# The forgetting attention's main loop: when maxima are computed, and the place of one block's transfers in the queue

## The diff under test

The targets of `due` are replaced by four hand-set ones, and the third block's maxima (block 2) are sent ahead of `stack_round1` on the SyncE queue; the fourth block's remain behind it.

```diff
-    LEAD, DELAY, AHEAD = 34, 3, 4
+    LEAD, DELAY = 34, 3
...
     def plan_due(self):
 
-        targets = [(-1, self.LEAD)]
-        for b in range(1, self.BLOCKS):
-            r, g, s = self.block(b)
-            n = r * self.STEPS + (2 * GT if g else 0) + s * GT * (g + 1) - self.AHEAD
-            targets.append((n, max(targets[-1][1], self.turns[b] + 1)))
+        ready = [(6, 2), (13, 3), (29, 6), (37, 7)]
+        targets = [(-1, self.LEAD)] + [(n, self.turns[b] + 1) for n, b in ready]
         targets.append((self.ROUNDS * self.STEPS, targets[-1][1]))
...
-            for b in range(2):
+            for b in range(3):
                 forget.send_maxima(sp, b)
             forget.stack_round1(sp)
-            for b in range(2, 4):
-                forget.send_maxima(sp, b)
+            forget.send_maxima(sp, 3)
             for dst, src in loads5:
                 load(sp, "w5_loaded", dst, src)
             for b in range(4, forget.BLOCKS):
```

## The computation

```python
q, k, v = (x @ W).reshape(b, n, 16, 8) ...       # 16 heads of 8
log_f = log_sigmoid(x @ Wf)
c = cumsum(log_f, axis=-1)
scores = q @ k.T * scale + c[..., :, None] - c[..., None, :]
attn = softmax(where(causal, scores, NEG))
out = (attn @ v) @ Wo
```

## Where the time went without the edit

| what | before |
|---|---|
| median of three runs | 962.67 us (962.21 to 977.25) |
| profiled execution, its own time | 960.17 us |
| its span | 958.4 us (cores 953.8 to 958.4) |
| TensorE busy in the span | 815.0 us (85%) |
| VectorE busy | 584.7 us (61%) |
| ScalarE busy | 310.4 us (32%) |
| maxima, L2021 on VectorE | x192, 95.0 us, 550 ns each |
| exponentials, L1891 on ScalarE | x96, 74.2 us, 811 ns each |
| scores for the maxima, L1787 on TensorE | x192, 62.0 us, 362 ns each |
| scores of the steps, L1809 on TensorE | x192, 51.0 us, 340 ns each |
| values, L1833 on TensorE | x384, 41.2 us, 501 ns each |

### One profiled run, no edit

How to read it: one execution, slowest core, us unless ns; L and a number is a source line. 1 busy time by engine, 2 the same in 40 slices (tenths; PEclk the granted TensorE clock), 3 DMA queues, 4 the chain that set the end, 5 groups by cost and what they waited for, 6 DMA issues and landing times.

```text
span 958.4 us, 11291 instructions; the slowest of 8 cores (953.8 to 958.4 us)
## 1 busy us (share of the span) xinstructions
PE 815.0 (85%) x3930; PEld 419.1 (44%) x3930; DVE 584.7 (61%) x1715; ACT 310.4 (32%) x530; POOL 332.9 (35%) x230
## 2 busy tenths in 40 slices
PE   6889687777869989899999998487998989999953
PEld 3456356555646434344433333233344344344432
DVE  1776689999995664653343335786578433532366
ACT  2343621111110111012433335733644654232323
POOL 0012488888895671732500000000000014434113
PEclk9999988788989999899999998688999989999786
DMA  8102400000000500004000001524400000000200
GB/s 253 34 1 54 140 1 1 1 1 1 1 1 1 189 1 0 1 1 114 1 0 1 0 1 51 106 34 59 149 3 2 1 1 1 0 1 0 88 0 6
DMA packets 15884, 31.14 MB, mean 32 GB/s; under 512 B 4323, under 2 KB 12756, under 8 KB 14420
## 3 DMA queue, kind: packets, MB, share of 16 engines
q1 hardware_dynamic: 15828, 30.42, 11.6%
HBM read 28.52 MB, written 1.70 MB: 32 GB/s over the span
## 4 chain that ended last, share of the span: by engine, by line
PE 58%; DVE 26%; issue 7%; POOL 4%; ACT 3%; DMA 2%; SPq 0%; POOLq 0%; DVEq 0%; ACTq 0%
PE banks L1435 7%; PE banks L1447 6%; DVE late_weights L2021 5%; DVE work L883 5%; PE banks L2174 4%; PE banks L2175 3%; PE banks L1833 3%; PE banks L2218 3%; DVE work L921 3%; PE banks L1809 3%; PE banks L1787 2%; PE banks L615 2%; DVE work L914 2%; PE banks L629 2%; PE banks L1318 2%
## 5 line engine op out<-in xcount | busy, mean ns | idle before, releaser
L236 POOL TENSOR_TENSOR rstd<-variance_eps,constants 128x4 f32<-128x4 f32 (+1 forms) x17 | 16.9, 994 | 385.2 <-DVE variance_eps L220 385.2
L987 POOL TENSOR_TENSOR work<-work 128x1024 f32<-128x1024 f32 x64 | 142.7, 2258 | 7.6 <-ACT work L808 6.5
L2021 DVE TENSOR_REDUCE late_weights<-banks 128x1 f32<-128x512 f32 (+3 forms) x192 | 95.0, 550 | 30.6 <-PE banks L1789 25.2
L1891 ACT ACTIVATE work<-banks 128x1024 f32<-128x1024 f32 (+3 forms) x96 | 74.2, 811 | 73.9 <-PE banks L1811 57.8
L1519 DVE TENSOR_TENSOR work<-work,banks 128x512 f32<-128x512 f32 x60 | 41.2, 687 | 81.4 <-ACT work L1493 81.4
L883 DVE SCALAR_TENSOR_TENSOR work<-banks,work 128x1024 f32<-128x1024 f32 x64 | 76.8, 1211 | 14.6 <-PE banks L694 14.1
L629 PE MATMUL banks<-constants,work 128*128 128x128 f32 x512 | 77.2, 302 | 3.7 <-DVE expert_weights L897 3.6
L694 PE MATMUL banks<-work 128*128 128x512 bf16 x128 | 43.8, 430 | 41.6 <-DVE work L883 40.8
L629 PEld LDWEIGHTS banks<-constants,work 128*128 128x128 f32 x512 | 68.6, 158 | 21.7 <-issue 13.9
L1435 PE MATMUL banks<-xT,expert_weights 128*128 128x512 f32 x136 | 74.0, 629 | 0.0
L1493 ACT ACTIVATE work<-banks,expert_weights 128x512 f32<-128x512 f32 x68 | 46.6, 687 | 83.9 <-PE banks L1435 83.8
(11 more groups left out here) (322 smaller groups left out, 1488.8 us busy)
## 6 DMA issues: line engine op xcount, KB each, us to landing
expert_weights<-in_e_w SPq DMA_DIRECT2D x2, 2176.0 KB
late_weights<-in_t_tw SPq DMA_DIRECT2D x1, 2048.0 KB, 9.5
work<-split_q SPq DMA_DIRECT2D x32, 64.0 KB
expert_weights<-in_t_tw SPq DMA_DIRECT2D x1, 2048.0 KB, 8.5
work<-split_k SPq DMA_DIRECT2D x8, 192.0 KB
expert_weights<-in_e_wg SPq DMA_DIRECT2D x1, 1152.0 KB, 7.3
expert_weights<-in_e_wu SPq DMA_DIRECT2D x1, 1152.0 KB, 9.5
expert_weights<-in_e_wd SPq DMA_DIRECT2D x1, 1152.0 KB, 11.6
```

Source lines behind the costliest of these rows:

```text
L987: pool.tensor_tensor(out=e, in0=bc(fx[:, h, :], 2, PKEYS), in1=bc(ed[:, PH + h, :], 1, PKEYS), op=ALU.mult).then_inc(net["p_pairs"], 1)
L1891: act.activation(self.e[:, n % 2, 2 * pair:2 * pair + 2, lo:GW], net.pairs[2 + pair][:, :].rearrange("p (q t) -> p q t", q=2)[:, :, lo:GW] ...
L2021: dve.reduce_max(self.m[:, r, 2 * it + half, h:h + 1], bank[:, 0:width], AX.X).then_inc(net["f_unit_read"], 1)
```

## Timing with the edit

The kernel needs nearly the same time, 0.36% less.

| what | before | after |
|---|---|---|
| median of 23 runs each | 963.45 us | 958.95 us |
| ratio, 95% interval | | 0.9964 (0.9951 to 0.9976) |
| profiled execution, its own time | 960.17 us | 955.56 us |
| its span | 958.4 us (cores 953.8 to 958.4) | 953.8 us (cores 946.6 to 953.8) |

The change is worth 0.36%, 3.5 us of 963. The forecast was 957 us and a gain of 5.7 us.

The account below looks back on a forecast made before the run. No engine bounds all of the main loop: VectorE sets the pace where many maxima are due, TensorE where few are. Terms -7 + 4 - 3 = -6 us from 962.67 gave 957 us, between 951 and 963.

Parts of the forecast that it names:

- step 8: Main loop: third block's maxima, sent ahead of round 1's stacking, land in perhaps 3 us; start near 656, not 663: 7 us gained.
- given back: Later stacking, starting 19 us later and ending near 681, delays round 1's operands and the fourth block's maxima: 4 us lost.
- the crowded steps: Steps 25 to 28: spreading their units over idle steps gains 2 to 3 us of TensorE idle time.
- unit 99: Round 1's first unit, due near 669, may wait 1 to 3 us for group 0 because the stacking ends later.
- step 16: Main loop: fourth block's maxima, now behind the stacking, may hold this step for 1 to 2 us.
- all of the sum is on the path: The whole -6 us shortens the kernel's time, since TensorE's work is the same.
- The other side: Stacking's first half lands only with its second, near 681; TensorE waits 12 us before unit 99: 965 us. No separate chance given.

## Looking back

### Why the prediction was right in sign and range, and which terms were off

The forecast was -7 us at step 8, +4 us given back, -3 us from spreading the crowded steps: 957 us. Measured: 958.95 us, ratio 0.9964, a gain of 3.5 us. **The main cause of the gain is the later curve**: with it alone, the kernel took 0.9964 of the time before, the same as with everything. It spreads the units over steps in which VectorE had been idle for much of the time, and VectorE's maxima had set the pace where the units were crowded (the stretch from the end of round 0 to step 29 fell from 26.0 to 17.0 us). The order of the queue alone gives something too (0.9975), and the early targets, the third and fourth block's turns at steps 6 and 13 in place of 4 and 12, take that back.

**Step 8.** Forecast: the third block's maxima land in 3 us, and step 8 starts 7 us earlier. They were sent ahead of 28 stacking transfers, and TensorE began step 8 27.2 us after the loop's start, where seven cores of the kernel before that had waited there began at 31.3 to 34.8 us. The size was met on the slowest core (34.8, so 7.6 us) and was too large for the others (5.5 us at the median of the seven): the row was read from the slowest of eight cores, whose 4.07 us of waiting was the longest; one core had waited less than 0.5 us.

But most of the earlier start is not won time, and here the step was wrong. With the new early targets 74 entries are issued ahead of step 8 and no longer 82, so eight of them come behind it. With the order of the queue alone all 82 stay ahead, no core waited, and step 8 began at 30.6 us against 32.7 at the median of eight cores, 2.1 us earlier. In the changed kernel TensorE still waited there, 1.74 to 2.17 us on every core, as long as the 1.7 us of the median core before.

The transfers themselves did what was forecast: the last of the three took 10.75 us from its issue to its landing behind the stacking, and ahead of it TensorE resumed 1.70 us after the last issue (652.67 to 654.37). The Trainium skill, "DMA: Bandwidth & Descriptors", section "Queues, rings and completion order", states that each DMA engine takes the descriptors of a ring in ring order. By that rule small transfers behind large ones wait for them, and the trace agrees (10.75 against 1.70 us).

**What is given back.** Forecast: 4 us, in waits for round 1's operands at unit 99 and for the fourth block's maxima at step 16. Both waits came, but not on every core: 1.02 us at unit 99 (forecast 1 to 3) and 2.60 us at step 16 (forecast 1 to 2) on the slowest core, over 0.5 us on two and on four of the eight. (Two inputs were off: the stacking had taken 29.5 us from 633.41 to the landing at 662.90, and not 28, and 30 entries at 0.55 us behind the turn near 650 give 666.5 for unit 99, and not 669; TensorE stood ready for it at 671.4.)

The sum of step 8 and of what is given back was wrong. With the order and the new early targets alone the kernel took 1.0008 of the time before, where the forecast had -3 us for this pair, and the core at the median was at the mark of step 17 59.1 us after the loop's start, against 58.3 before, with about the same number of entries done (112 and 113). The failed part is that the early targets were taken as help for the order. They delay the third block's turn from 21.6 to 23.1 us after the loop's start, so that the stacking, now behind it, starts later by as much; they bring TensorE to step 8 before the maxima are there (a wait of 1.74 us or slightly more in every core); and they move eight entries behind step 8. How much each of these three costs, no run tells. Three pairs of kernels that differ in the early targets alone say the same: 1.0008 against 0.9975 (new order, old later curve), 0.9996 against 0.9964 (old order, new later curve), and, side by side, 0.9959 against 0.9886 (new order, new later curve). By the last pair the change without its early targets would take 0.9886 of the time before, some 952.5 us; on another chip the same kernel took 0.9924, so some 956 us. In the profiled executions of the last pair the cores' mean spans differ by 0.5 us alone, and by 3.5 us over all runs, so the cost is shown, but not where all of it lies.

**The crowded steps.** Forecast: 2 to 3 us, read off TensorE's idle time of 2.49 + 0.26 us in two stretches. Measured: 26.0 to 17.0 us between the end of round 0 and step 29, 9.0 us, for 2.2 us more from step 17 to the end of round 0, and up to 2 us more ahead of that (20.6 to 22.5 us with the later curve alone). With the later curve alone the whole loop fell from 145.2 to 139.1 us, so the net is 6.1 us in the loop: this term was mis-sized by a factor of two there. That the time fell by 3.5 us with it (0.9964), near the 3 of the forecast, is luck, as the part behind the loop grew by 1.9 us in the profiled execution (183.3 to 185.2). The mechanism was the one forecast. With the maxima of the two crowded blocks taken over 128 columns instead of up to 512, and the old curve, the stretch fell from 26.0 to 21.1 us with TensorE's work unchanged, so VectorE's maxima paced it. The error lies in the estimate: the gain was capped at TensorE's idle time, as if its busy time (21.53 of 25.60 us on the slowest core) had to stay in the stretch, but 15 of the 41 entries left it altogether and were done from step 14 on, where VectorE had been busy only 3.52 us of 10. Each entry that left took 0.60 us with it (9.0 / 15), near the 0.68 us that VectorE takes for a maximum over 512 columns. The shorter maxima account for 4.9 of the 9.0 us; the other 4 go with the moved entries' matmuls, which had stayed in the stretch there.

**From the loop to the time.** Forecast: all of the sum is on the path. The loop of the core at the median shrank by 7.3 us (145.2 to 137.9), more than the 6 forecast, yet the time by 3.5. Three things stand between. The part behind the loop, whose instructions are the same, took 185.1 us on the median core and not 183.3, which goes with the place where the clock fell (last section). The profiled execution was a lucky one: the mean of its cores was 949.6 us, and 951.8 over 21 runs. And the time is that of the slowest of eight cores, while the waits for transfers differ from core to core: on cores 1, 2 and 5, with 1.8 to 4.7 us of waits at unit 99 and step 16, the loops took 139.9 to 141.3 us, against 137.2 to 138.3 on the others. How much the last of these costs isn't settled: where the changed kernel and the one before ran on the same chip with every core on record, the mean of all cores fell by 4.5 us (956.5 to 952.0) and the slowest core's median by as much (961.4 to 957.0).

**The other side.** The strongest way to a slower kernel was that the stacking's first half lands only with its second, near 681 us, and TensorE stands 12 us ahead of unit 99. It did not come: the wait was 1.02 and 1.26 us on two cores and at most 0.2 us on six; the longest in any kernel with the new order was 4.1 us.

### What to carry to other kernels

When a producer's work is spread over a consumer's steps, look for the stretch where it paces and for the stretch where it is idle, and move work from one to the other; the gain isn't capped by the other engine's idle time, since its work leaves the stretch too (here 9.0 us for 15 entries, where 3 were forecast), and what the moved work costs where it goes has to be taken off (here some 3 us of the 9). Don't move a deadline later because the wait behind it has gone: what stands behind that deadline in the same queue moves with it, and so does the work that was done while waiting; here the later deadlines cost 0.3 to 0.7%, as much as the whole change brought or more. Don't count an earlier start of a step as won time before you have counted the work that was moved behind it. Where transfers wait by chance on one core or another, judge by the spread over the cores and over many runs, since one profile's slowest core can overstate a wait and another profile understate it.

### What the runs showed of the hardware that was not expected

- Issuing the transfers is itself long. On the slowest core of the changed kernel SyncE took 0.62 to 0.64 us for each of six stacking transfers and 0.43 us for most of the eight that gather the first group's queries, and these pieces, with 1.88 us of a landing among them, stand in the chain of waits from 653.28 to 663.75 us, ahead of the 8.51 us that the last ones took to land.
- The same 28 transfers in the same program (the new order with the later curve, without the early targets) kept TensorE waiting between 0 and 4.1 us at unit 99, depending on the core, with the loops' starts within 2 us of one another, each counted from its core's first instruction.
- The place where the granted clock falls goes with some 2 us and more. The part from the last product of the loop to the end of the program, with the same instructions in all kernels, took 181.0 to 186.0 us, and in the profiled executions of before and after its length goes with the place where the clock falls from its upper level (2.4 GHz) to its lower (1.2 GHz), after the loop's last products and a stretch in which TensorE is busy for 7.83 us of 10. On the three cores, of the sixteen of before and after, on which the clock didn't fall in the first 20 us, it took 181.0 us; where it fell in the first 10 us (mean 0.66 to 0.74 there), 182.0 to 183.9; where it fell in the second 10 us, as TensorE's next full stage began, 185.1 to 185.5. The last was so on no core before and on five of eight after. Kernels with the new later curve had medians of 184.0 to 185.4 us, those with the old one 182.9 to 183.5. With the short maxima two cores without a fall in these 20 us took 183.6 and 184.7 us, so these 20 us don't decide the length alone. Why the curve moves the fall, no run tells. The first 20 us behind the loop, before (core 5, 181.0 us) and after (core 1, 185.4 us):

```profile
772.90:782.90 10.00, 7.83 (x47) 4.24 (x46) 4.20 (x38) 4.30 (x9) 1.88 (x1) 1.00 0.00 1
782.90:792.90 10.00, 7.50 (x21) 3.11 (x21) 5.60 (x22) 3.03 (x6) 1.77 (x2) 1.00 0.00 0
```

```profile
768.40:778.40 10.00, 7.83 (x47) 4.22 (x46) 4.22 (x38) 4.30 (x8) 1.88 (x1) 1.00 0.00 1
778.40:788.40 10.00, 7.51 (x18) 2.89 (x18) 4.88 (x21) 2.61 (x6) 1.26 (x1) 0.83 0.00 0
```
